# A tenth one-hot table in a DLRM tower: four of seven blocks, and one buffer for the staging, z, pairs and hidden layers

### What is the reference?

```python
e = jnp.stack([tbl_0[ids[:, 0]], ..., tbl_25[ids[:, 25]]], axis=1)
combined = jnp.concatenate([e, dense_x[:, None, :]], axis=1)
z = jnp.einsum('bfd,bgd->bfg', combined, combined)[:, TRIU_I, TRIU_J]
h = jnp.concatenate([z, dense_x], axis=1)
h = jnp.maximum(h @ W_top1 + b_top1, 0.0)      # 479 x 512
h = jnp.maximum(h @ W_top2 + b_top2, 0.0)      # 512 x 256
y = h @ W_top3                                 # 256 x 1
```

### What was edited?

Table 2 (1250 rows) becomes a tenth one-hot table, in ten chunks of 125 rows, in blocks 3 to 6 (tiles 7 to 14); in the other tiles it is still gathered. Its staging buffer is its own, it is loaded after the weights, and it is split into high and low parts in tile 2, gap 3. The index of a chunk is counted through tables of unequal length. `z`, `pairs`, `h1` and `h2` become parts of the buffer that stages the other nine tables, and `rows` has one more row per tile. Lookups are spread evenly within each block, and the second lookup of a gap follows the MLP pieces and the transposes. A tile with ten one-hot tables has two transpose units (8, 8) in place of three (8, 8, 1). The loops of ScalarE follow those of TensorE.

```diff
-ONE_HOT = [0, 1, 4, 8, 9, 13, 17, 21, 23]
-ONE_HOT_ROWS = 1000
+ONE_HOT = [0, 1, 4, 8, 9, 13, 17, 21, 23, 2]
...
-CROWS = ONE_HOT_ROWS // CHUNKS
+CROWS = 125
+CHUNKS_OF = [CHUNKS] * (NO - 1) + [10]
+FIRST_CHUNK = [sum(CHUNKS_OF[:k]) for k in range(NO + 1)]
...
-LOOKUPS = (TILES // 2 - 1) * NO
+BLOCKS = TILES // 2 - 1
+WIDE_BLOCKS = [3, 4, 5, 6]
+TABLES_OF = [NO if b in WIDE_BLOCKS else NO - 1 for b in range(BLOCKS)]
+FIRST_LOOKUP = [sum(TABLES_OF[:b]) for b in range(BLOCKS + 1)]
+LOOKUP = [(b, k) for b in range(BLOCKS) for k in range(TABLES_OF[b])]
+LOOKUPS = len(LOOKUP)
 HEAD_LOOKUPS = 8
+SPLIT_AT = (2, 3)
...
-    return 0 if t in (0, LAST) else NO
+    return 0 if t in (0, LAST) else TABLES_OF[(t - 1) // 2]
...
-    gaps = GAPS * (LAST - 3) + 3
-    return min(LOOKUPS, HEAD_LOOKUPS + -(-n * (LOOKUPS - HEAD_LOOKUPS) // gaps))
+    due = [3 + GAPS * 2 * b for b in range(BLOCKS)]
+    if n <= due[0]:
+        return HEAD_LOOKUPS + -(-n * (TABLES_OF[0] - HEAD_LOOKUPS) // due[0])
+    for b in range(1, BLOCKS):
+        if n <= due[b]:
+            return FIRST_LOOKUP[b] + -(-(n - due[b - 1]) * TABLES_OF[b] // (due[b] - due[b - 1]))
+    return LOOKUPS
...
-        rows = sb("rows", [P, ROW_BUFS, NG, DIM])
+        rows = sb("rows", [P, ROW_BUFS, NG + 1, DIM])
         ct = sb("ct", [P, 2, GROUPS, SBLK, NF])
-        raw = sb("raw", [P, RAW_BUFS, CHUNKS * DIM])
-        pairs = sb("pairs", [PCHUNK, 2, PCHUNKS, BLOCK])
+        shared = sb("shared", [P, RAW_BUFS * CHUNKS * DIM])
+        raw_last = sb("raw_last", [P, CHUNKS_OF[-1] * DIM])
         dense_t = sb("dense_t", [P, DENSE_BUFS, BLOCK])
-        h1 = sb("h1", [P, N1, BLOCK])
-        h2 = sb("h2", [P, N2, BLOCK])
...
+        z = shared[:, ends[0]:ends[1]].rearrange("p (h c g) -> p h c g", h=2, c=GCOLS)
+        pairs = shared[0:PCHUNK, ends[1]:ends[2]].rearrange("p (h c n) -> p h c n", h=2, c=PCHUNKS)
+        h1 = shared[:, ends[2]:ends[3]].rearrange("p (c n) -> p c n", c=N1)
+        h2 = shared[:, ends[3]:ends[4]].rearrange("p (c n) -> p c n", c=N2)
...
+            load_table(sp, NO - 1)
...
-            pool.iota(row_no_i[:], [[1, CHUNKS]], base=0, channel_multiplier=CHUNKS).then_inc(consts_made, 1)
+            for a, n in ((0, CHUNKS), (CHUNKS, CHUNKS_OF[-1])):
+                pool.iota(row_no_i[:, a:a + n], [[1, n]], base=0, channel_multiplier=n).then_inc(consts_made, 1)
...
-                k = q % NO
-                if q < NO:
-                    pe.wait_ge(lo_made, q + 1)
+                b, k = LOOKUP[q]
+                if b == 0 or k == NO - 1:
+                    pe.wait_ge(lo_made, k + 1)
                 if q > HEAD_LOOKUPS and q % 2:
                     spread((q + 1) // 2)
-                for c in range(CHUNKS):
+                chunks = CHUNKS_OF[k]
+                for c in range(chunks):
...
-                    hot = one_hot[:, (q * CHUNKS + c) % OH_BUFS, :]
-                    pe.matmul(table_bank(q), tab_hi[0:CROWS, k, c, :], hot, start=(c == 0), stop=False)
-                    pe.matmul(table_bank(q), tab_lo[0:CROWS, k, c, :], hot, start=False,
-                              stop=(c == CHUNKS - 1)).then_inc(one_hot_used, 1)
+                    hot = one_hot[:, (chunks_before(q) + c) % OH_BUFS, :]
+                    pe.matmul(table_bank(q), tab_hi[0:CROWS, FIRST_CHUNK[k] + c, :], hot, start=(c == 0), stop=False)
+                    pe.matmul(table_bank(q), tab_lo[0:CROWS, FIRST_CHUNK[k] + c, :], hot, start=False,
+                              stop=(c == chunks - 1)).then_inc(one_hot_used, 1)
...
-                        transposes(t + 1, 1)
-                        transposes(t + 1, 2)
-                    for q in gap_lookups(t, g):
+                        for u in range(1, len(t_units(t + 1))):
+                            transposes(t + 1, u)
+                    for q in gap_lookups(t, g)[:1]:
                         look_up(q)
                     if g == 1 and t < LAST:
                         transposes(t + 1, 0)
                     fill(t, g)
+                    for q in gap_lookups(t, g)[1:]:
+                        look_up(q)
...
+                    if (t, g) == SPLIT_AT:
+                        split_high(NO - 1)
...
+                    if (t, g) == SPLIT_AT:
+                        split_low(NO - 1)
```

More of the change, by code:

```diff
@@ L165, in by_act, with chunks_before @@
     return q < HEAD_LOOKUPS and c in ACT_CHUNKS
+def chunks_before(q):
+    return sum(CHUNKS_OF[k] for b, k in LOOKUP[:q])
 def act_made_count(q, c):
@@ L174, in dve_made_count @@
 def dve_made_count(q, c):
-    return CHUNKS * q + c + 1 - act_made_count(q, c)
+    return chunks_before(q) + c + 1 - act_made_count(q, c)
 def pair_rows():
@@ L199, in sem @@
             return ctx.enter_context(nc.semaphore(name))
-        tab_hi = sb("tab_hi", [P, NO, CHUNKS, DIM], F32R)
-        tab_lo = sb("tab_lo", [P, NO, CHUNKS, DIM], F32R)
+        tab_hi = sb("tab_hi", [P, FIRST_CHUNK[NO], DIM], F32R)
+        tab_lo = sb("tab_lo", [P, FIRST_CHUNK[NO], DIM], F32R)
         looked_up = sb("looked_up", [P, 2, NO, BLOCK])
-        rows = sb("rows", [P, ROW_BUFS, NG, DIM])
+        rows = sb("rows", [P, ROW_BUFS, NG + 1, DIM])
         ct = sb("ct", [P, 2, GROUPS, SBLK, NF])
-        raw = sb("raw", [P, RAW_BUFS, CHUNKS * DIM])
-        pairs = sb("pairs", [PCHUNK, 2, PCHUNKS, BLOCK])
+        shared = sb("shared", [P, RAW_BUFS * CHUNKS * DIM])
+        raw_last = sb("raw_last", [P, CHUNKS_OF[-1] * DIM])
         dense_t = sb("dense_t", [P, DENSE_BUFS, BLOCK])
-        h1 = sb("h1", [P, N1, BLOCK])
-        h2 = sb("h2", [P, N2, BLOCK])
         w1_sb = sb("w1_sb", [P, PCHUNKS + 1, HID1])
@@ L223, in dlrm @@
         pick = sb("pick", [NO, NO, P], F16)
-        row_no_i = sb("row_no_i", [P, CHUNKS], I32)
-        row_no = sb("row_no", [P, CHUNKS])
+        row_no_i = sb("row_no_i", [P, CHUNKS + CHUNKS_OF[-1]], I32)
+        row_no = sb("row_no", [P, CHUNKS + CHUNKS_OF[-1]])
         ident = sb("ident", [P, P])
         idx = sb("idx", [P, TILES, TABLES], I32)
-        z = raw[:].rearrange("p r n -> p (r n)")[:, 0:2 * GCOLS * GROUPS].rearrange(
-            "p (h c g) -> p h c g", h=2, c=GCOLS)
+        raw = shared[:].rearrange("p (r n) -> p r n", r=RAW_BUFS)
+        ends = [0]
+        for n in (2 * GCOLS * GROUPS, 2 * PCHUNKS * BLOCK, N1 * BLOCK, N2 * BLOCK):
+            ends.append(ends[-1] + n)
+        z = shared[:, ends[0]:ends[1]].rearrange("p (h c g) -> p h c g", h=2, c=GCOLS)
+        pairs = shared[0:PCHUNK, ends[1]:ends[2]].rearrange("p (h c n) -> p h c n", h=2, c=PCHUNKS)
+        h1 = shared[:, ends[2]:ends[3]].rearrange("p (c n) -> p c n", c=N1)
+        h2 = shared[:, ends[3]:ends[4]].rearrange("p (c n) -> p c n", c=N2)
         ids_int = ct[0:NO, 1].rearrange("p g s f -> p (g s f)")[:, 0:BATCH].bitcast(I32)
@@ L247, in dlrm @@
         raw_loaded = [sem(f"raw_loaded{r}") for r in range(RAW_BUFS)]
+        raw_last_loaded = sem("raw_last_loaded")
         hi_made = sem("hi_made")
@@ L274, in load_table, with raw_table, split_table @@
         def load_table(eng, k):
-            src = tables[ONE_HOT[k]].rearrange("(p c) d -> p (c d)", c=CHUNKS)
-            r = k % RAW_BUFS
+            src = tables[ONE_HOT[k]].rearrange("(p c) d -> p (c d)", c=CHUNKS_OF[k])
             for a, b in ((0, WIDE), (WIDE, CROWS)):
-                eng.dma_start(raw[a:b, r, :], src[a:b, :]).then_inc(raw_loaded[r], 16)
+                if k == NO - 1:
+                    eng.dma_start(raw_last[a:b, :], src[a:b, :]).then_inc(raw_last_loaded, 16)
+                else:
+                    eng.dma_start(raw[a:b, k % RAW_BUFS, :], src[a:b, :]).then_inc(raw_loaded[k % RAW_BUFS], 16)
+        def raw_table(k):
+            return raw_last[0:CROWS, :] if k == NO - 1 else raw[0:CROWS, k % RAW_BUFS, :]
+        def split_table(tab, k):
+            return tab[0:CROWS, FIRST_CHUNK[k]:FIRST_CHUNK[k + 1], :].rearrange("p c d -> p (c d)")
         def ct_features(t, first, n):
@@ L292, in gathered_rows @@
         def gathered_rows(t, f):
-            if f < NO:
+            if f < NO - (t not in (0, LAST)):
                 return looked_up[:, 1].rearrange("p k n -> p (k n)")[:, f * DIM:(f + 1) * DIM]
-            return rows[:, t % ROW_BUFS, f - NO, :]
+            return rows[:, t % ROW_BUFS, f - NO + 1, :]
         def gram_view(t, gu, b):
@@ L372, in _ @@
             sp.dma_start(ids_int, ids_rows).then_inc(ids_loaded, 16)
-            for k in range(NO):
+            for k in range(NO - 1):
                 if k >= RAW_BUFS:
@@ L435, in spread_pair @@
                 for q in range(2 * p, min(2 * p + 2, LOOKUPS)):
-                    at = q // NO * BLOCK + P
-                    mm = pe.matmul(bank[:, q % 2, :], pick[:, q % NO, :], ids16[:, at:at + BLOCK],
+                    b, k = LOOKUP[q]
+                    at = b * BLOCK + P
+                    mm = pe.matmul(bank[:, q % 2, :], pick[:, k, :], ids16[:, at:at + BLOCK],
                                    start=True, stop=True)
```

(68 more changed lines are left out.)

### Where does the old version spend its time?

How to read it: one execution, slowest core, us unless ns; L and a number is a source line. 1 busy time by engine, 2 the same in 40 slices (tenths; PEclk the granted TensorE clock), 3 DMA queues, 4 the chain that set the end, 5 groups by cost and what they waited for, 6 DMA issues and landing times.

```text
span 403.2 us, 13673 instructions
## 1 busy us (share of the span) xinstructions
PE 345.5 (86%) x5933; PEld 295.3 (73%) x5933; DVE 249.0 (62%) x578; ACT 176.3 (44%) x412; POOL 284.6 (71%) x299
## 2 busy tenths in 40 slices
PE   2777979978899999998999999999999868449697
PEld 1566768867788888887888788788888756337586
DVE  3974698877576878688867887788858410202100
ACT  3894606462726262524434353526262515121333
POOL 8887777777777777777777777777777777777000
PEclk9986689989999999999999999999999987957899
DMA  8994122443322434243424442252425242533020
GB/s 199 249 258 121 46 55 55 93 87 96 78 67 68 96 85 89 69 95 85 89 56 94 103 83 66 67 103 79 89 67 125 62 83 55 123 72 91 14 49 8
DMA packets 62753, 35.99 MB, mean 89 GB/s; under 512 B 51616, under 2 KB 56441, under 8 KB 62685
## 3 DMA queue, kind: packets, MB, share of 16 engines
q0 software_dynamic: 9280, 19.02, 18.8%
q1 hardware_dynamic: 52694, 15.44, 18.4%
q10 hardware_dynamic: 720, 0.66, 0.6%
HBM read 29.33 MB, written 5.76 MB: 87 GB/s over the span
## 4 chain that ended last, share of the span: by engine, by line
PE 44%; POOL 36%; issue 13%; DVE 3%; DMA 2%; POOLq 0%; ACT 0%; DVEq 0%
POOL rows L426 30%; PE table_out L471 9%; PE table_out L472 7%; PE ring L511 7%; PE mlp L527 7%; PE mlp L535 5%; POOL looked_up L426 5%; PE ring L493 4%; DVE one_hot L731 3%; DMA rows<-in_tbl,idx 2%; PE mlp L529 2%; PE spread_ids L437 1%; PE mlp L539 1%; POOLq L191 0%; POOL pick L411 0%
## 5 line engine op out<-in xcount | busy, mean ns | idle before, releaser
L426 POOL DMA_INDIRECT rows<-in_tbl,idx x272 | 260.8, 959 | 82.9 <-issue 82.3
L731 DVE TENSOR_SCALAR one_hot<-spread_ids,row_no 125x256 fp32r<-125x256 f32 x476 | 191.7, 473 | 10.8 <-PE table_out L472 5.7
L471 PE MATMUL table_out<-one_hot,tab_hi 125*128 125x256 f32 x472 | 127.6, 305 | 8.6 <-ACT one_hot L606 3.9
L472 PE MATMUL table_out<-one_hot,tab_lo 125*128 125x256 f32 x472 | 120.8, 290 | 0.0
L471 PEld LDWEIGHTS table_out<-one_hot,tab_hi 125*128 125x128 f32 x472 | 92.5, 196 | 17.9 <-issue 6.3
L472 PEld LDWEIGHTS table_out<-one_hot,tab_lo 125*128 125x128 f32 x472 | 93.0, 197 | 0.1
L749 DVE COPY raw<-ring 123x104 f32<-123x104 f32 x64 | 21.8, 340 | 88.6 <-PE ring L511 86.8
L511 PEld LDWEIGHTS ring<-ct 128*27 128x27 f32 x4096 | 46.8, 106 | 26.5 <-issue 20.4
L611 ACT COPY ct<-ring 128x1024 f32<-128x1024 f32 (+1 forms) x35 | 48.4, 1402 | 37.0 <-PE ring L493 37.0
L511 PE MATMUL ring<-ct 128*27 128x26 f32 x4096 | 56.2, 194 | 6.7 <-issue 3.3
L593 ACT COPY looked_up<-table_out 128x256 f32<-128x256 f32 x59 | 22.5, 381 | 76.5 <-PE table_out L472 76.2
(11 more groups left out here) (40 smaller groups left out, 181.0 us busy)
## 6 DMA issues: line engine op xcount, KB each, us to landing
z_dram<-raw SPq DMA_DIRECT2D x64, 87.8 KB
rows<-in_tbl,idx POOLq DMA_INDIRECT x272, 2.6
raw<-in_tbl SPq DMA_DIRECT2D x9, 448.0 KB
pairs<-z_dram SPq DMA_DIRECT2D x14, 117.0 KB
pairs<-z_dram SPq DMA_DIRECT2D x7, 104.0 KB
w_sb<-in_W_top SPq DMA_DIRECT2D x1, 702.0 KB
dense_t<-in_dense_cols ACTq DMA_DIRECT2D x5, 128.0 KB, 2.4
w_sb<-in_W_top SPq DMA_DIRECT2D x1, 512.0 KB
```

The costliest lines, as they stand in the source:

```text
L426: pool.indirect_dma_start(gathered_rows(t, f), None, tables[table], bass.IndirectOffsetOnAxis(ap=idx[:, t, table:table + 1], axis=0)).then ...
L471: pe.matmul(table_bank(q), tab_hi[0:CROWS, k, c, :], hot, start=(c == 0), stop=False)
L472: pe.matmul(table_bank(q), tab_lo[0:CROWS, k, c, :], hot, start=False, stop=(c == CHUNKS - 1)).then_inc(one_hot_used, 1)
L731: dve.tensor_scalar(one_hot[:, (q * CHUNKS + c) % OH_BUFS, :], ids_bank(q)[0:CROWS, q % 2, :], row_no[0:CROWS, c:c + 1], None, ALU.is_equa ...
```

### How long did it take before?

| | before |
|---|---|
| time, median of 3 runs | 404.15 us (402.4 to 406.69) |
| the profiled execution | 405.01 us |
| its span in the profile | 403.2 us, mean granted clock of TensorE 0.937 |
| busy: TensorE matmul, weight load | 345.5 us (86%), 295.3 us (73%) |
| busy: VectorE, ScalarE, GpSimd | 249.0 us (62%), 176.3 us (44%), 284.6 us (71%) |
| chain that ended last | TensorE 44%, GpSimd 36%, issue 13%, VectorE 3%, DMA 2% |
| gathers (line 426) | 272 into `rows`, 959 ns of one; 18 into `looked_up`, 1158 ns |
| one-hot compares on VectorE (line 731) | 476, 191.7 us busy, 473 ns of one |
| lookup matmuls (lines 471 and 472) | 472 and 472, 127.6 and 120.8 us busy |

### What did the forecast say?

The prediction took GpSimd's gathers and TensorE to share the limit. It took 10.0 us off 404.2 us for eight gathers and added 3 us for TensorE and VectorE, giving 397.2 us, forecast 397 us, range 391.5 to 403 us.

### Did it help?

The edit cost 1.2% of the run time.

| | before | after |
|---|---|---|
| time, median | 403.63 us (20 runs, 401.77 to 406.69) | 410.05 us (20 runs, 405.04 to 412.4) |
| ratio to before | | 1.0123 (95% interval 1.0094 to 1.0152) |
| span of the profiled execution | 403.2 us | 408.3 us |
| last transpose starts, from there to the end | 375.3 us, 27.9 us | 380.5 us, 27.8 us |

The change made the kernel slower by 1.2%. The ratio compares the fast runs alone, all 20 before and 15 of the 20 after (the other five took over 1.5% more than the fastest one), so it is nearer to 1 than 410.05 / 403.63. The forecast was 397 us.

A forecast was written before the change was run, and what follows sets the result against it.

The forecast's parts named there:

- Eight gathers fewer take 10 us off GpSimd: GpSimd's path to the end: one gather fewer in eight tiles, 8 x 1.25 = 10.0 us, last rows near 365 us.
- TensorE gets about 9 us and absorbs most of it: TensorE, about 9 us later at 320 us, absorbs most in 18.1 us idle (300 to 370 us), leaving 2 to 4.
- The lookup of ten chunks: TensorE: ten chunks take 2.6 us, about 2.8 with the spread of ids; four such added lookups make 11 us.
- the sum: Whole kernel: 404.2 - 10.0 + 3 = 397.2 us.
- VectorE may hold TensorE for 1 us in gaps with two lookups: VectorE gets 40 compares of 473 ns, 19 us in 170 us; in gaps with two lookups TensorE may wait, 1 us.
- the range: Forecast time of the whole kernel: 391.5 to 403 us around 397 us.
- The way to the other side, VectorE's compares as the limit of the middle at 407 us: Middle: VectorE's 19 us of compares become the limit, TensorE over 12 us late, end at 407 us; slower: 0.11.
- the 0.11 that I gave to slower: Whole kernel: chance of slower by over 1% is 0.11, against 0.72 for faster by over 1%.
- The shared staging takes no time: Staging buffers: no time, as the tables are split before z is written and the tenth has its own buffer.

### Why was the prediction wrong?

**The main cause.** The change took 10.4 us off the span (403.2 to 392.8 us, in the kernel with the cause below taken away) and put 15.5 us on it (392.8 to 408.3 us). Its schedule puts two lookups into gap 3 of each tile from 4 to 11, the gap in which VectorE also copies a transposed unit for 2.1 us. VectorE then has the copy and 16 compares in one piece (8.3 us), or the copy and eight compares (5.1 us) when the ids are spread between the two lookups. TensorE, which may not spread the next ids before these compares are done, waits 1.3 to 1.6 us in each of the eight gaps: with one short wait elsewhere 12.7 us between 150 and 340 us, against 2.1 before. Behind three of these waits the granted clock falls to 1.2 GHz for some 3 us, another 5.1 us. With only that copy given to ScalarE, and every lookup where it was, the kernel took 394.9 us in place of 410.05; its profile has 2.3 us of that wait and no lowered clock there, and its span is 392.8 us in place of 408.3. With the copy left on VectorE and the second lookup moved out of gap 3 into a later gap 2, so that nothing came earlier, the kernel took 398.4 us.

**Eight gathers fewer take 10 us off GpSimd: right, and 1 us too high.** The last gather started at 364.0 us and not at 372.48, 8.5 us earlier; GpSimd also started 0.3 us later, as the forecast allowed. In the changed kernel this bought nothing, since TensorE came to the last rows 16 us late; with the copy on ScalarE the rows landed at 366.2 us in place of 375.0, TensorE was waiting, and the span was 10.4 us under the 403.2 us of before. Of these 10.4 us 8.8 are the rows; the other 1.6 us, from the last rows to the end (26.6 us for 28.2), were not forecast, and their cause is open.

**TensorE gets about 9 us and absorbs most of it: right in kind.** The lookup of ten chunks was forecast at 2.6 us; in the changed kernel one runs from 245.81 us to the MLP piece at 248.31 us, 2.5 us:

```profile
245.81 0.39 PE L510 MATMUL table_out<-one_hot,tab_hi 125*128 125x256 f32 x1
...
248.31 1.46 PE L566 MATMUL mlp<-shared,w_sb 117*128 117x256 f32 x6
```

With the copy on ScalarE TensorE reached its last spread of ids 10.6 us later than in the kernel before, near the 9 us forecast. I left 2 to 4 us of it at the end, 3 us in the sum. With the copy on ScalarE nothing of it was left there.

**VectorE may hold TensorE for 1 us in gaps with two lookups: this step failed.** The sum had 404.2 - 10.0 + 3 us, with at most that 1 us for VectorE in it. It named the place and missed the size: 12.7 - 2.1 = 10.6 us of added waits and 5.1 us of clock, 15.7 us. I had priced VectorE by its total, 19 us in a stretch where it is three quarters busy, and had not counted how many gaps hold two lookups (ten after, four before), nor what else VectorE does in those. The price of the clock was not in the sum at all. Without this loss the kernel took 394.9 us, inside the range.

**The way to the other side, VectorE's compares as the limit of the middle at 407 us: right engine, wrong mechanism.** VectorE's rate was never the limit: the kernel with the copy on ScalarE makes the same 516 compares, VectorE is busy 38.76 us of the 50 from 250 to 300 us, and TensorE 49.80. What counted was where they stand. That rival, taken as bursts instead of a rate, should have had more than the 0.11 that I gave to slower; the range, up to 403 us, was too low at its upper end for a kernel whose two bounds lie within some us of one another.

**The shared staging takes no time: right.** With it, the load and the split of the tenth table kept, but none of its lookups and the lookups spread as before, the kernel took 403.1 us, ratio 0.9982 with an interval that holds 1.

**What the schedule costs depends on who bounds.** With the changed schedule and no tenth table the kernel took 403.9 us, the same as before, though its waits for VectorE are 7.5 us: GpSimd sets the end there. That kernel has four pairs of lookups beside the copy in tiles 4 to 11; the eight of the changed kernel cost 15.5 us with GpSimd relieved. What eight pairs would cost in a kernel bound by GpSimd was not run.

**Open.** Whether lookups made two or three later matter by themselves was not separated: the kernel with the lookups spread evenly as before took 395.8 us with three more early lookups and fewer pairs on the copy, and the kernel with the copy on ScalarE took 394.9 us without them, both with GpSimd's last rows near 366 us as the bound. The copy on ScalarE was not tried in the kernel before, so it is not shown that all of 410.05 - 394.9 us belongs to the change's own pairs; that 2.1 us of this wait and no lowered clock stand in the same stretch of before bounds what it could have won there.

### What carries over to other kernels?

When work moves from a bound engine to others, count it per slot of the schedule and not by the total: write down for each slot what the feeding engine does between two of its hand-overs, and look for the slot in which everything falls together. A total that is three quarters busy says nothing of a slot with 8.3 us of work in one piece. And when the schedule is rounded, look where the rounding puts the doubled items: here rounding down in place of up was worth 12 us, and giving one copy to an engine that was less than half busy 15 us.

### What did the hardware show that I had not expected?

In the changed kernel the granted clock of TensorE fell to 1.2 GHz behind single waits of 1.56 to 1.61 us, in a stretch where it was otherwise busy nearly without a break: windows of 4 us (the width of the table) in which it was busy 2.40, 2.44 and 2.59 us were followed by windows with a granted clock of 0.57, 0.58 and 0.66. Not each such wait did it: in the same kernel the window from 232 to 236 us was busy 2.44 us as well, and no lowered clock followed. Of eight waits of 1.26 to 1.61 us three had a lowered clock behind them; with the old order within a gap four waits of 3.2 to 3.3 us all had. With the second lookup in a gap 2 the longest of these waits was 0.9 us, and no window between 150 and 350 us had a lowered clock. So for nearly the same sum of waits, 12.7 and 13.3 us, the missing clock was 5.1 us in one kernel and 10.2 us in the other.
